# Attention, mixing and routed experts in one kernel: drain, plan and first expert groups reordered, row columns on ScalarE, v of images 1 to 3 in float32

## The edit

- v of images 1 to 3: two float32 products in place of six float32r ones; the splits of wv and x (ScalarE and GpSimd) are gone.
- The columns with the output row and the weight are written by ScalarE two steps earlier, from ids kept in float32, and no longer by GpSimd ahead of the scatter.
- Drain: a second loop on VectorE with its own order; the positions' products stand first in TensorE's late steps; one batch of 6 filler matmuls in place of one per step; each tile is scattered a step earlier.
- Plan: the schedule is summed from differences by four instructions with an accumulator, transposed in one product instead of four, and copied as 4 x 128 and not 1 x 512; the work for the padding rows comes behind it.
- Experts' stage: transposes of one group, then hidden(n), transposes(n+1), outputs(n) for the first two groups; later outputs(n-1) before transposes(n+2). 14 fillers ahead of it, not 24.

```diff
-WARM = 24
+WARM = 14
+EARLY = 2
@@ TensorE, v projection
-                    terms = [(x[:, n % 2, a, :], w[:, a, :]) for a in range(CH)
-                             for x, w in ((x_hi, wv_hi), (x_hi, wv_lo), (x_lo, wv_hi))]
+                terms = [(xc[:, b % 2, a, j * P:(j + 1) * P], wv[:, a, :]) for a in range(CH)]
@@ GpSimd
-                if s + 1 < SPLITS:
-                    x_low(s + 1)
...
-            def complete_rows(t):
+            def rows_complete(t):
 
                 pool.wait_ge(slot_done, t + 1)
-                pool.wait_ge(u2_copied, t + 1)
-                g.tensor_copy(rows[:, t % RB, :, ID].bitcast(I32), out_ids[:, t, :]).then_inc(cols_done, 1)
-                g.tensor_copy(rows[:, t % RB, :, WEIGHT], top[:, t % 4, 0:2]).then_inc(cols_done, 1)
-                pool.wait_ge(cols_done, 2 * t + 2)
+                pool.wait_ge(cols_done, t + 1)
...
-            for s in range(NT, NT + LAST):
+            for s in range(NT, NT + S_POS):
...
+                if s == NT:
+                    send(s - S_SEND)
+                send(s - S_POS)
@@ ScalarE
-                if s + 1 < SPLITS:
-                    x_high(s + 1)
...
+                for t in tiles(s, S_ROUTE):
+                    a.activation(rows[:, t % RB, :, ID], out_ids[:, t, :], ACT.Copy)
+                    act.wait_ge(top_done, t + 1)
+                    a.activation(rows[:, t % RB, :, WEIGHT], top[:, t % 4, 0:2], ACT.Copy).then_inc(cols_done, 1)
@@ TensorE, drain
+                if s >= NT + S_MIX:
+                    positions(s - S_POS)
...
-                if s > NT:
+                if s == NT + S_TURN:
 
                     for _ in range(DRAIN_WARM):
                         m.matmul(bank[7][:, :], ones_b[:, :], warm[:, :], start=True, stop=True)
@@ VectorE, drain
+            for s in range(NT, NT + S_ROUTE - 1):
...
+                slots(s - S_POS)
+                for t in tiles(s, S_ROUTE):
+                    route(t)
+                    if t == NT - 2:
+                        slots(t)
...
+            slots(NT - 1)
@@ VectorE, plan
+            v.tensor_tensor(drow[:, :], rowt[:, 1:3 * NE + 1], rowt[:, 0:3 * NE], ALU.subtract).then_inc(plan, 1)
+            for c in range(2):
+                v.scalar_tensor_tensor(out=junk[:, 1, c], in0=tincl, scalar=entry[:, c:c + 1], in1=drow[:, :],
+                                       op0=ALU.is_le, op1=ALU.mult, accum_out=sums[:, c:c + 1]).then_inc(plan, 1)
+            for c in range(2):
+                v.scalar_tensor_tensor(out=junk[:, 0, c], in0=tincl, scalar=entry[:, c:c + 1],
+                                       in1=next_e[:, :, :].rearrange("p a e -> p (a e)"),
+                                       op0=ALU.is_le, op1=ALU.mult, accum_out=sched[:, c:c + 1]).then_inc(sched_done, 1)
...
+            v.tensor_copy(sched_i, sched_p).then_inc(sched_out, 1)
@@ TensorE, plan
-            for j in range(4):
-                mm = m.matmul(sched_p[:, j * P:(j + 1) * P], sched[:, j // 2, j % 2:j % 2 + 1], ident[:, :],
-                              start=True, stop=True)
+            m.matmul(sched_p, sched[:, :], ident[:, :], start=True, stop=True).then_inc(sched_mm, 1)
@@ TensorE, experts
-            for n in range(2):
-                transposes(n)
-            for n in range(GROUPS):
+            transposes(0)
+            for n in range(EARLY):
                 hidden(n)
+                transposes(n + 1)
+                outputs(n)
+            transposes(EARLY + 1)
+            for n in range(EARLY, GROUPS):
+                hidden(n)
+                if n > EARLY:
+                    outputs(n - 1)
                 if n + 2 < GROUPS:
                     transposes(n + 2)
-                if n >= 1:
-                    outputs(n - 1)
             outputs(GROUPS - 1)
```

More of the change, by code:

```diff
@@ L160, in attention_moe @@
         plan_f = t1b.rearrange("p b n -> p (b n)")
-        at_i, at_x = (plan_f[:, i * 6 * NE:(i + 1) * 6 * NE].rearrange("p (c e) -> p c e", c=2) for i in range(2))
+        drow = plan_f[:, 0:3 * NE]
         plan_x = xt.rearrange("p b n -> p (b n)")
         tincl, texcl = (plan_x[:, (24 + 3 * i) * NE:(27 + 3 * i) * NE] for i in range(2))
-        rowt = sb("rowt", [P, 3 * NE])
+        rowt = sb("rowt", [P, 3 * NE + 1])
+        next_e = sb("next_e", [P, 3, NE])
         padr = sb("padr", [P, NE])
@@ L292, in side_of, with entries @@
             return slice((k % 2) * HID, (k % 2 + 1) * HID)
-        def entries(n):
-            return bass.ds(n * 2 * GROUP, 2 * GROUP)
+        def entries(what, n):
+            at = n * 2 * GROUP
+            part = 2 * what + at // P
+            return sched_i[part:part + 1, at % P:at % P + 2 * GROUP]
         CHUNKS = NT // CG
@@ L408, in load_group @@
             def load_group(n):
-                start = loaded(sp, starts, sched_i[0:1, 1, entries(n)], NE * CAP)
+                start = loaded(sp, starts, entries(1, n), NE * CAP)
                 if n == 0:
@@ L560, in _, with send @@
                     scale_by_sums(s)
-            for s in range(NT, NT + LAST):
+            def send(t):
+                rows_complete(t)
+                scatter_rows(t, 0)
+                scatter_rows(t, 1)
+            for s in range(NT, NT + S_POS):
                 for t in tiles(s, S_TURN):
@@ L702, in keys_copied @@
             def keys_copied(n):
-                expert = loaded(act, experts, sched_i[0:1, 0, entries(n)], NE - 1)
+                expert = loaded(act, experts, entries(0, n), NE - 1)
                 if n >= 2:
@@ L716, in _ @@
             keys_copied(0)
-            for n in range(2):
-                transposed(n)
-            for n in range(GROUPS):
+            transposed(0)
+            for n in range(EARLY):
+                keys_copied(n + 1)
+                transposed(n + 1)
+                weighted(n)
+            transposed(EARLY + 1)
+            for n in range(EARLY, GROUPS):
                 if n + 1 < GROUPS:
                     keys_copied(n + 1)
+                if n > EARLY:
+                    weighted(n - 1)
                 if n + 2 < GROUPS:
                     transposed(n + 2)
-                if n >= 1:
-                    weighted(n - 1)
             weighted(GROUPS - 1)
@@ L762, in _ @@
                 v_evac(0, j)
-            for s in range(NT + S_POS):
+            for s in range(NT):
                 work = proj_work(s)
@@ L816, in _ @@
                     dve.wait_ge(sig_done, t + 1)
-                    after(dve, cols_done, 2 * (t - 3))
+                    after(dve, cols_done, t - 3)
                     v.max(top[:, t % 4], sig[:, t % 2]).then_inc(top_done, 1)
@@ L862, in _, with second_sum @@
                     v_evac(work[0], work[1])
+            def second_sum(t):
+                dve.wait_ge(h_mm, t + 1)
+                dve.wait_ge(t1b_done, t + 1)
+                v.tensor_tensor(t2[:, t], h_at(t), t1b[:, t % 2], ALU.add).then_inc(t2_done, 1)
+                dve.wait_ge(t2_done, t + 1)
+                v.bn_stats(bn2[:, t % 2], t2[:, t]).then_inc(bn2_done, 1)
+                dve.wait_ge(bn2_done, t + 1)
+                after(dve, nmr2_done, t - 1)
+                v.bn_aggr(mv2[:, t % 2], bn2[:, t % 2]).then_inc(mv2_done, 1)
@@ new lines, in slots @@
+            def slots(t):
+                dve.wait_ge(pos_mm, t + 1)
+                v.tensor_tensor(spot[:, t % 2], pos_p, ebase[:, :], ALU.add).then_inc(spot_done, 1)
+                if t < NT - 1:
+                    v.tensor_tensor(seen[:, :], seen[:, :], hotb[:, t % 2], ALU.add).then_inc(seen_done, 1)
+                dve.wait_ge(spot_done, t + 1)
+                v.tensor_tensor(picked[:, t % 2], hot[:, t % 2],
+                                spot[:, t % 2].unsqueeze(1).to_broadcast([P, 2, NE]), ALU.mult).then_inc(picked_done, 1)
+                dve.wait_ge(picked_done, t + 1)
+                after(dve, scattered[t % RB], 32 * (t // RB))
+                with nc.allow_low_precision(reason="a sum of whole numbers below 2**24, written as int32"):
+                    v.tensor_reduce(slot[:, t % RB], picked[:, t % 2], AX.X, ALU.add).then_inc(slot_done, 1)
@@ new lines, in route @@
+            def route(t):
+                dve.wait_ge(ex_done, t + 1)
+                v.tensor_scalar(ex1[:, t % 2], ex[:, t % 2], 1.0, None, ALU.add).then_inc(ex1_done, 1)
+                dve.wait_ge(ex1_done, t + 1)
+                v.reciprocal(sig[:, t % 2], ex1[:, t % 2]).then_inc(sig_done, 1)
+                dve.wait_ge(sig_done, t + 1)
+                after(dve, cols_done, t - 3)
+                v.max(top[:, t % 4], sig[:, t % 2]).then_inc(top_done, 1)
+                dve.wait_ge(top_done, t + 1)
+                v.max_index(topi[:, t % 2], top[:, t % 4], sig[:, t % 2]).then_inc(topi_done, 1)
+                dve.wait_ge(topi_done, t + 1)
+                v.tensor_tensor(hot[:, t % 2], iota_e[:, 0:2, :], topi[:, t % 2, 0:2].unsqueeze(2).to_broadcast([P, 2, NE]),
```

(100 more changed lines are left out.)

112 lines of the change are left out of this document (31 added, 81 removed).

## The program it belongs to

```python
q, k, v = 1x1 convolutions of x                      # 32, 32 and 256 channels
energy = einsum('bci,bcj->bij', qf, kf).reshape(b, h, w, h, w)
attn = softmax(energy, axis=-1)                      # over the last 32
x = gamma * einsum('bchk,bhwkv->bcwv', v, attn) + x
t = tokens(x)
u = layer_norm(t)
t = t + u @ W1 + (memory @ u) @ W2 + bias            # memory: band of 32 tokens
u = layer_norm(t)
sel = sigmoid(u @ expert_sel.T)                      # 32 experts
sel_val, sel_idx = top_k(sel, 2)
w = zeros.at[token, sel_idx].add(sel_val)
hid = relu(einsum('td,edh->teh', u, keys))           # 64 hidden
t = t + einsum('teh,te,ehv->tv', hid, w, values)
```

## Where the time went without the edit

| what | value |
|---|---|
| median of 3 runs | 492.98 us |
| profiled execution: its time, its span | 491.26 us, 489.5 us |
| mean granted TensorE clock | 0.911 of full |
| PE busy | 385.7 us (79%) |
| DVE busy | 372.0 us (76%) |
| POOL busy | 339.5 us (69%) |
| ACT busy | 204.0 us (42%) |
| first softmax scaling on POOL, last one | 20.4 us, 287.1 us |
| L597, sends of expert outputs on POOL | 80, mean 988 ns, first at 347.3 us, last at 452.4 us |
| idle of POOL ahead of L597 | 40.9 us in all, 13.9 us ahead of the first |

### Its profile

The page is one execution under the profiler, slowest core; times in us unless marked ns, Lnnn a source line. Parts: engine busy times, 40 slices in busy tenths (PEclk is TensorE's granted clock), DMA queues, the critical chain, the costliest instruction groups (busy, mean ns, idle before and its releaser), DMA issues.

```text
span 489.5 us, 10836 instructions
## 1 busy us (share of the span) xinstructions
PE 385.7 (79%) x3291; PEld 285.6 (58%) x3295; DVE 372.0 (76%) x1055; ACT 204.0 (42%) x493; POOL 339.5 (69%) x528
## 2 busy tenths in 40 slices
PE   8899999998999998999999987767976765560000
PEld 4677777876777876777767675325754554340000
DVE  3888999999899999999999976470555565580456
ACT  3324554444455354454444443202864665540000
POOL 6556668888878888878888886741477777677000
PEclk9999999999899999999999999778998888895555
DMA  6997001411011111111121101127776665520798
GB/s 217 334 211 196 14 24 44 130 46 57 32 41 38 55 37 64 34 44 55 35 67 44 45 22 43 57 87 226 214 214 203 186 186 151 147 74 20 292 402 334
DMA packets 31321, 57.79 MB, mean 118 GB/s; under 512 B 6524, under 2 KB 22286, under 8 KB 30765
## 3 DMA queue, kind: packets, MB, share of 16 engines
q1 hardware_dynamic: 22816, 34.99, 24.8%
q0 software_dynamic: 7296, 17.92, 10.3%
q10 hardware_dynamic: 1152, 4.19, 2.1%
HBM read 34.85 MB, written 25.64 MB: 124 GB/s over the span
## 4 chain that ended last, share of the span: by engine, by line
POOL 28%; PE 22%; issue 15%; DVE 13%; SPq 11%; DMA 8%; ACT 1%; DVEq 1%; POOLq 1%; ACTq 0%
SPq L421 8%; POOL prob L534 7%; POOL slot_rows L502 6%; PE bank L1161 6%; DMA xc_or_xin<-expert_outputs 5%; POOL rstd L496 4%; PE bank L1045 3%; POOL expert_outputs L597 3%; DMA expert_outputs<-vT,dest 2%; POOL t1b L522 2%; PE bank L1089 2%; POOL rstd L494 2%; PE bank L1019 2%; DVE gmax L773 2%; SPq L271 2%
## 5 line engine op out<-in xcount | busy, mean ns | idle before, releaser
L1161 PE MATMUL bank<-vT,prob 128*128 128x256 f32 x512 | 120.1, 388 | 4.1 <-POOL prob L534 3.9
L597 POOL DMA_INDIRECT expert_outputs<-vT,dest x80 | 79.0, 988 | 40.9 <-DVE vT L970 19.9
L1161 PEld LDWEIGHTS bank<-vT,prob 128*128 128x128 f32 x512 | 96.0, 192 | 17.9 <-POOL prob L534 5.6
L502 POOL DMA_INDIRECT slot_rows<-rows,slot x64 | 69.1, 1079 | 15.5 <-POOL rows L529 9.2
L534 POOL TENSOR_TENSOR prob<-prob,ginv 128x1024 f32<-128x1024 f32 x32 | 61.4, 1918 | 14.7 <-DVE ginv L837 13.9
L1204 PE MATMUL E<-ident,xc_or_xin 128*128 128x128 f32 x160 | 25.4, 310 | 23.8 <-DMA xc_or_xin<-slot_rows 23.7
L641 ACT ACTIVATE u<-t,rstd 128x256 f32<-128x256 f32 x32 | 19.2, 599 | 58.0 <-POOL rstd L498 58.0
L822 DVE TENSOR_REDUCE gsum<-prob 128x32 f32<-128x1024 f32 x32 | 38.6, 1206 | 3.9 <-ACT prob L664 3.6
L496 POOL TENSOR_TENSOR rstd<-rstd,half_neg 128x1 f32<-128x1 f32 x64 | 36.5, 570 | 5.3
L777 DVE TENSOR_TENSOR prob<-E,gmax 128x1024 f32<-128x1024 f32 x32 | 39.2, 1224 | 1.1
L981 DVE COPY rows<-values_s 64x256 f32 x112 | 34.1, 327 | 7.5 <-issue 6.6
(11 more groups left out here) (190 smaller groups left out, 901.1 us busy)
## 6 DMA issues: line engine op xcount, KB each, us to landing
xc_or_xin<-slot_rows SPq DMA_DIRECT2D x48, 129.0 KB
xc_or_xin<-slot_rows SPq DMA_DIRECT2D x64, 64.5 KB
xt<-x_tok SPq DMA_DIRECT2D x32, 128.0 KB, 2.2
values_s<-values SPq DMA_DIRECT2D x2, 2048.0 KB, 29.6
vT<-expert_outputs SPq DMA_DIRECT2D x8, 512.0 KB, 8.8
xc_or_xin<-expert_outputs SPq DMA_DIRECT2D x8, 512.0 KB, 11.0
out<-t ACTq DMA_DIRECT2D x8, 512.0 KB, 6.7
xc_or_xin<-x_cm SPq DMA_DIRECT2D x3, 1024.0 KB, 9.2
```

Source lines behind the costliest of these rows:

```text
L502: g.indirect_dma_start(out=slots_d, out_offset=bass.IndirectOffsetOnAxis(ap=slot[:, t % RB, r:r + 1], axis=0), in_=rows[:, t % RB, r, :], ...
L597: g.indirect_dma_start(out=pair_d, out_offset=bass.IndirectOffsetOnAxis(ap=dest[:, n % NB, k:k + 1], axis=0), in_=yb[:, n % NB, k, :], in_ ...
L1161: mm = m.matmul(av_p, pr[:, j, :], vT[:, b % 2, j, :], start=(j == 0), stop=(j == KB - 1))
```

## Measured

New time over old: 0.9703, so faster.

| | before | after |
|---|---|---|
| median of the runs | 493.18 us | 478.56 us |
| ratio, 95% interval | | 0.9703 [0.9663, 0.9744] |
| profiled execution: its time, its span | 491.26, 489.5 us | 478.70, 477.0 us |
| PE / DVE / POOL / ACT busy | 385.7 / 372.0 / 339.5 / 204.0 us | 377.4 / 367.6 / 312.6 / 203.3 us |
| mean granted TensorE clock | 0.911 | 0.905 |

The kernel became 3.0% faster. The medians differ by 14.6 us, the two profiled spans by 12.5 us. One execution of the changed kernel took 2040.71 us; the ratio leaves it out (the median of the other three is 478.41), and nothing here explains it.

A forecast was written before the change was run, and what follows sets the result against it. The prediction saw another bound in each stretch, GpSimd's chain in loop steps with the split of x; 5 + 5 + 3.5 = 13.5 us off 492.98 gave 479.5 us, 8 in 10 between 472 and 486.5.

The forecast's parts named there:

- Loop: Attention loop, steps 0 to 23: split and column copies leave GpSimd, 0.2 us a step over 24 steps, 5 us.
- Drain and plan: After the loop: fewer fillers, last scatter about 3.7 us earlier, plan about 3 us less work, shorter load path; 5 us.
- Experts' stage: Last stage: first outputs about 5 us sooner in the new order, part given back as stalls, 3.5 us kept.
- The feared costs: Slower, chance 0.03: ScalarE's two copies lengthen each of 32 steps by 0.5 us, lower clock eats drain's gain, 498 us.

## Looking back

### Why the prediction was right

The kernel became 3.0% faster, by 14.6 us (493.18 to 478.56); 13.5 us and 479.5 us were forecast. The main cause is that three stretches of the critical path became shorter and the stages behind them gave nothing back in the profiled pair: the attention loop by 5.0 us, drain and plan by 3.6, the start of the experts' stage by 4.35, together 12.9, of which 12.5 arrive at the end. The sum came out close partly by luck: the drain was taken 1.4 us too large, the experts' stage 0.85 too small, and the loop's figure is a rounded average that hides larger gains and losses.

- **Loop, forecast 5 us, measured 4.97.** Said: in the steps with a v projection GpSimd's program holds the step at 8.92 us, and without the split of x and the column copies the next bound is reached. Shown: with only TensorE's products changed, which made its work 0.15 us a step longer, the step stayed at 8.91 us and the last softmax scaling moved by 0.45 us; with the splits gone too it was 8.22 us and moved by 4.90. The column copies alone, moved from GpSimd to ScalarE, gave 8.52 us and 5.25. What is wrong in the step is the engine that was to bind next: VectorE near 8.5 us was forecast, but by the chain of waits in the changed kernel it is TensorE, at 8.3; the forecast put no price on its float32 products, which take longer than the six they replace (from the transposes ahead to the routing products behind 1.60 us and not 1.45). And 0.2 us a step over 24 steps was an average: twelve steps (8 to 13, 16 to 21) gained 0.4 to 0.8 us each, 7.7 in all. Steps 1 to 7 gained next to nothing, nor did steps 14 and 15, which also project keys and queries; steps 22 and 23, which do so too, took 1.28 and 0.45 us more than before, and the last step 0.94 more (8.12 and not 7.18). Why these became longer stays open. The forecast also did not see that each of the two parts was enough alone; moving both off GpSimd brought no more than one.
- **Drain and plan, forecast 5 us, measured 3.6. This is the mis-sized term.** Said: about 6 us of fillers stand ahead of the position products, the last scatter starts 3.7 us earlier and sets the end, the plan loses 3 us and falls under the scatters, and the way to registers and loads is shorter. Shown: the plan became 2.9 us shorter (8.74 us from the last position product to the schedule's copy, then 5.84), and nearly all of that counted, since SyncE queued the first load 1.4 us behind the copy in both kernels: the schedule, not the scatters, still ended last, and the way from the copy to the load became no shorter. With the old plan put back, it took 8.43 us again. The last scatter did start earlier, by 3.1 us counted from the last scaling, but the drain on the path, up to the last position product, gained only 0.67 us. The fillers did stand on the path, for 5.94 us, but TensorE would have waited for most of that time anyway: without them it waited 1.91, 0.80 and 2.29 us for VectorE's routing ahead of the last three position products. In that execution the granted clock also fell to 0.72 between 296 and 300 us (1.00 before), and four mixing products took 0.6 us and not 0.4. With the fillers put back in the changed kernel, the clock was 1.00 there, the products took 0.39 to 0.40, and the last position product came only 0.35 us later. That the fillers were what held the clock is not shown, as its low stretches also moved between executions of the same drain.
- **Experts' stage, forecast 3.5 us, measured 4.35.** Said: the first outputs start 5 us sooner, and part is given back as stalls because the row loads are nearly as slow. Shown: the first outputs came 5.3 us sooner after the first row load (11.91 us behind it, and 17.19 before). With the old order put back, the first send came 19.66 us after the first row load instead of 15.41, and the last send 4.5 us later. Nothing was given back in this pair: from the first send to the last it was 105.04 us before and 104.97 after, and each has one pause of about 3.05 us, behind a wait of TensorE for loaded rows.
- **The feared costs did not come.** ScalarE's two copies a step were to hold up its evictions. They take 0.19 us each, and TensorE waits for nothing in the step.
- **Where the bound shows.** In the loop before (100 to 160 us) GpSimd was busy for 50.7 of 60 us, VectorE 56.5 and TensorE 58.0. Still the chain of waits of a whole step ran through GpSimd alone, longer products on TensorE did not lengthen the step, and taking two small copies off GpSimd shortened it by 0.4 us: GpSimd's gaps of 0.1 to 0.3 us between dependent small operations are part of its program but not of its busy time. The Trainium skill's "Perfetto Trace Analysis", section "Identifying the Most-Contended Engine", takes the engine with the highest occupancy, which between GpSimd and VectorE would be VectorE (for TensorE it asks for other measures than the busy time of its products). The measurement differs from that rule here.
- **What stays open.** The interval is 0.8% wide, and from the first send to the last it was 102.0 to 107.8 us in the profiled executions of this case's kernels. The 79 steps of 1.29 us make 101.9 of that; the rest is almost all pauses of 1.25 to 3.62 us in which rows were loaded late: none with the old plan or the fillers put back, one before and after the change, two with only v or only its products changed and with the experts' order put back. Why their number differs is not explained. One pause more or less moves an execution by about 3 us, as much as the plan is worth.

### What to carry to other kernels

When three engines are each over 80% busy, judge the bound by whose program runs without a wait on another engine, small gaps included, and not by busy time. Here moving one small piece off that engine brought the step near the next engine's sum, and a second piece brought nothing more. A serial stage that starts late (here 80 sends of 1.29 us) is worth starting earlier: the first send came 12.9 us sooner, and so did the last. Before pricing fillers by their own length, look for what the engine would wait for without them: 5.94 us of fillers on the path hid about 5 us of waits. And price a rewrite on each engine by itself: fewer products were not less time, and the gain came from the splits that they no longer needed.

### What the runs showed of the hardware

A VectorE addition of 128 x 32 in float32 took 0.15 us, but 0.66 us where it started 0.1 us after GpSimd's addition of 128 x 256. It then ended 0.03 to 0.04 us after GpSimd's, in all seven cases between 90 and 200 us. In the one of 0.15 us shown, GpSimd's addition was in its last 0.11 us. From VectorE's and GpSimd's timeline before:

```profile
163.41 0.15 DVE L800 TENSOR_SCALAR ex<-ex 128x32 f32<-128x32 f32 x1
...
171.70 0.73 POOL L522 TENSOR_TENSOR t1b<-t,biasb 128x256 f32<-128x256 f32 x1
171.81 0.66 DVE L800 TENSOR_SCALAR ex<-ex 128x32 f32<-128x32 f32 x1
```

Its mean from 100 to 200 us was 435 ns before, 190 with only v changed, 309 with only the column copies moved and 148 after the whole change, so emptying GpSimd gave VectorE up to 0.29 us a step as well in this operation. The Trainium skill's "GPSIMD Engine Reference", section "1. Specifications", says that GpSimd's interfaces to SBUF are shared with VectorE, which contend in some of VectorE's modes and with two SBUF inputs; the two durations agree with that, though no run here separates these cases.

Two float32 products with 256 columns (recorded as four) took TensorE longer than six float32r ones: 1.60 us and not 1.45 for the same stretch of a step, both at a granted clock of 1.00.

The granted clock fell to the lower of its two levels (1.2 of 2.4 GHz) for parts of the drain in kernels that ran the same loop, and at different places: between 292 and 296 us it was 0.67 with the experts' order put back and 1.00 in the changed kernel, between 296 and 300 us 0.90 and 0.72. The programs of the two up to there are the same. So spans of the drain differ by about 1 us between executions, and a term of that size can't be read from one profiled pair.
